# Turned probabilities: where the split into four transfers stands, at the store or at the load

### What does this kernel compute?

```python
sim = jnp.einsum('bcn,bcm->bnm', q, k) * tc ** (-0.5)
attn = jax.nn.softmax(sim, axis=-1)
ctx = jnp.einsum('bnm,bcm->bcn', attn, v)
out = _proj(ctx, o_w, o_g, o_b)      # 1x1 conv to 512 channels, affine, ReLU; then x + out
```

### What was edited?

The scratch tensor in DRAM is laid out by key row first. The store of a chunk becomes four transfers, each of 32 partitions of `probs` (each partition 4 pieces of 1 KB); the load becomes one transfer, 4 KB contiguous per partition. The counts of the semaphores follow.

```diff
-        probs_dram = nc.dram_tensor("probs_scratch", (2, NCH, NQ, P, KT * QUAD), F32, kind="Internal").ap()
+        probs_dram = nc.dram_tensor("probs_scratch", (2, NCH, P, NQ, KT * QUAD), F32, kind="Internal").ap()
...
             def store_turned(t, parity, c):
                 sp.wait_ge(turned, START + t * NCH + c + 1)
-                sp.dma_start(probs_dram[parity, c].rearrange("r p f -> p r f"),
-                             probs[:, c].rearrange("p (r f) -> p r f", r=NQ)).then_inc(turn_stored[c], 16)
+                for a in range(NQ):
+                    sp.dma_start(probs_dram[parity, c, :, a].rearrange("(r j) f -> j r f", j=QUAD),
+                                 probs[a * QUAD:(a + 1) * QUAD, c].rearrange("j (r f) -> j r f", r=NQ))\
+                        .then_inc(turn_stored[c], 16)
 
             def load_turned(t, parity, c):
                 sp.wait_ge(pt_split, START + t * NCH + c - 1)
                 sp.sem_inc(raw_free, 1)
-                sp.wait_ge(turn_stored[c], START + t * 16 + 16)
-                for r in range(NQ):
-                    sp.dma_start(pt_raw[r * QUAD:(r + 1) * QUAD, c % 2].rearrange("i a m j -> i a (m j)"),
-                                 probs_dram[parity, c, r].rearrange("(a i) f -> i a f", i=QUAD))\
-                        .then_inc(pt_in[c], 16)
+                sp.wait_ge(turn_stored[c], START + t * (16 * NQ) + 16 * NQ)
+                sp.dma_start(pt_raw[:, c % 2].rearrange("p a m j -> p (a m j)"),
+                             probs_dram[parity, c].rearrange("p a f -> p (a f)")).then_inc(pt_in[c], 16)
...
-                act.wait_ge(pt_in[c], t * (16 * NQ) + 16 * NQ)
+                act.wait_ge(pt_in[c], t * 16 + 16)
...
-                    dve.wait_ge(turn_stored[j // 2 + 1], START + t * 16)
+                    dve.wait_ge(turn_stored[j // 2 + 1], START + t * (16 * NQ))
```

More of the change, by code:

```diff
@@ L1023, in turn @@
                     if c == 0:
-                        dve.wait_ge(turn_stored[0], START + t * 16)
+                        dve.wait_ge(turn_stored[0], START + t * (16 * NQ))
                     else:
@@ L1107, in attend @@
                         for c in range(NCH):
-                            dve.wait_ge(turn_stored[c], START + (b + 1) * (NT * 16))
+                            dve.wait_ge(turn_stored[c], START + (b + 1) * (NT * 16 * NQ))
                         coefficients(b + 1)
```

### What did one profiled run look like?

The page is one execution under the profiler, slowest core; times in us unless marked ns, Lnnn a source line. Parts: engine busy times, 40 slices in busy tenths (PEclk is TensorE's granted clock), DMA queues, the critical chain, the costliest instruction groups (busy, mean ns, idle before and its releaser), DMA issues.

```text
span 2200.7 us, 31229 instructions
## 1 busy us (share of the span) xinstructions
PE 1963.7 (89%) x9656; PEld 1636.2 (74%) x9656; DVE 1189.7 (54%) x2244; ACT 883.1 (40%) x1282; POOL 889.7 (40%) x516
## 2 busy tenths in 40 slices
PE   0689989898989989898968999989898989898986
PEld 0568878787877878787756787778787878787875
DVE  5986655555454545454549665545454544444451
ACT  0553333434343434343447333443343433434343
POOL 0245433434343434344334552343343434433443
PEclk9999999999999999999979999999999999999998
DMA  6022155657575766666663222656566665657574
GB/s 217 20 77 76 53 167 178 200 172 224 172 228 174 213 193 190 193 197 186 207 219 121 82 91 79 193 169 207 173 197 184 183 183 169 188 165 216 162 217 135
DMA packets 358314, 366.98 MB, mean 167 GB/s; under 512 B 25600, under 2 KB 324864, under 8 KB 358272
## 3 DMA queue, kind: packets, MB, share of 16 engines
q1 hardware_dynamic: 358272, 366.46, 54.9%
HBM read 206.97 MB, written 159.38 MB: 166 GB/s over the span
## 4 chain that ended last, share of the span: by engine, by line
PE 44%; issue 19%; POOL 14%; DMA 8%; DVE 6%; SPq 4%; ACT 3%; POOLq 0%; DVEq 0%; ACTq 0%
PE ps L715 28%; POOL pt_lo L289 12%; PE ps L782 11%; PE ps L783 5%; DMA pt_raw<-probs_scratch 3%; DMA x_res<-in_x_dram 2%; DVE x_blk L907 2%; DMA probs_scratch<-probs 2%; DMA out_dram<-y_out 2%; SPq L406 2%; POOL y_out L247 1%; DVE bn_part L1241 1%; DVE max_part L1235 1%; ACT probs L589 1%; ACT y_out L616 1%
## 5 line engine op out<-in xcount | busy, mean ns | idle before, releaser
L289 POOL TENSOR_TENSOR pt_lo<-pt_raw,pt_hi 128x1024 fp32r<-128x1024 f32 x256 | 612.6, 2393 | 762.5 <-ACT pt_hi L596 762.5
L782 PE MATMUL ps<-v_hl,pt_hi 128*128 128x512 f32 x2048 | 733.7, 401 | 18.4 <-POOL pt_lo L289 18.3
L596 ACT CAST pt_hi<-pt_raw 128x1024 fp32r<-128x1024 f32 x256 | 268.5, 1049 | 786.1 <-DMA pt_raw<-probs_scratch 772.8
L783 PE MATMUL ps<-v_hl,pt_lo 128*128 128x256 f32 x2048 | 577.3, 282 | 0.0
L1016 DVE TENSOR_SCALAR_CACHE_REDUCE probs<-ps 128x512 f32<-128x512 f32 x512 | 346.7, 690 | 314.2 <-PE ps L715 252.3
L715 PE MATMUL ps<-k_hi,q_hi 128*128 128x512 f32 x1024 | 424.3, 414 | 99.8 <-DVE probs L1016 93.1
L1027 DVE STREAM_TRANSPOSE probs<-probs 128x1024 f32<-128x1024 f32 x256 | 318.9, 1246 | 315.8 <-ACT probs L589 300.1
L782 PEld LDWEIGHTS ps<-v_hl,pt_hi 128*128 128x128 f32 x2048 | 387.7, 189 | 118.6 <-issue 12.9
L715 PE MATMUL ps<-k_lo,q_hi 128*128 128x512 f32 x1024 | 412.4, 403 | 0.0
L715 PE MATMUL ps<-k_hi,q_lo 128*128 128x512 f32 x1024 | 411.2, 402 | 0.0
L783 PEld LDWEIGHTS ps<-v_hl,pt_lo 128*128 128x128 f32 x2048 | 389.6, 190 | 2.4
(11 more groups left out here) (126 smaller groups left out, 2146.6 us busy)
## 6 DMA issues: line engine op xcount, KB each, us to landing
probs_scratch<-probs SPq DMA_DIRECT2D x256, 512.0 KB, 3.7
pt_raw<-probs_scratch SPq DMA_DIRECT2D x1024, 128.0 KB, 2.8
x_res<-in_x_dram SPq DMA_DIRECT2D x96, 256.0 KB, 3.3
x_img<-in_x_dram SPq DMA_DIRECT2D x16, 1024.0 KB, 10.7
out_dram<-y_out SPq DMA_DIRECT2D x64, 256.0 KB, 4.6
x_blk<-in_x_dram SPq DMA_DIRECT2D x28, 512.0 KB, 3.7
q_scratch<-lin SPq DMA_DIRECT2D x32, 256.0 KB, 2.0
q_raw<-q_scratch SPq DMA_DIRECT2D x64, 128.0 KB, 2.8
```

The lines of the kernel that those rows point to most:

```text
L289: nc.gpsimd.tensor_tensor(pt_lo[:, c].rearrange("p m (a j) -> p m a j", a=NQ), pt_raw[:, c % 2].rearrange("p a m j -> p m a j"), pt_hi[:, ...
L596: nc.scalar.copy(pt_hi[:, c].rearrange("p m (a j) -> p m a j", a=NQ), pt_raw[:, c % 2].rearrange("p a m j -> p m a j")).then_inc(pt_hi_don ...
L782: nc.tensor.matmul(bank, pt_hi[:, c, k], v_hl[:, m], start=(m == 0), stop=False)
L783: last = nc.tensor.matmul(bank[:, 0:TC], pt_lo[:, c, k], v_hl[:, m, 0:TC], start=False, stop=(m == NT - 1))
```

### How long did it take before?

| | before |
|---|---|
| time, median of 3 runs | 2203.85 us (2202.83 to 2204.41) |
| profiled execution, its own time | 2202.49 us |
| its span | 2200.7 us |
| PE busy | 1963.7 us (89%) |
| DVE busy | 1189.7 us (54%) |
| ACT busy | 883.1 us (40%) |
| POOL busy | 889.7 us (40%) |
| DMA, share of 16 engines' span | 54.9%, 358272 packets |
| probs_scratch<-probs | 256 issues of 512 KB, median 3.7 us to landing |
| pt_raw<-probs_scratch | 1024 issues of 128 KB, median 2.8 us to landing |

### What did the forecast say?

The prediction took TensorE to bound the attention stage, stopping for long only at block ends. +8 us at 14 block ends and -6 us from the merged load gave +2 us, 2206 us, within 2190 to 2224 us.

### Did it help?

The edit cost 0.84% of the run time.

The changed kernel takes 2221.15 us (median of 4 runs, 2218.64 to 2223.59) against 2203.45 us (2202.83 to 2204.41) of the kernel before: a ratio of 1.0084, 95% interval 1.0067 to 1.0102, slower by 17.7 us. The profiled execution has a span of 2221.8 us, 21.1 us more than before.

A forecast was written before the change was run, and what follows sets the result against it.

The forecast's parts named there:

- near tie of the forecast: Whole kernel: +2 us, to 2206 us; chances 0.30 faster, 0.36 within 0.2%, 0.34 slower.
- path that the prediction priced: Whole kernel: output transfer lands no later, 10 us back, 2194 us; or full 2.8 us at 14 ends, 2237 us, unlikely.
- the later issue is half eaten by a shorter queue: Block ends: second output transfer issued 2.8 us later, lands about 0.6 us later; +8 us over 14 ends.
- the merged load pays 6 us at the first and last tile of an image: Image's first and last tiles: load 1.4 us shorter, chunks sooner; -6 us, within the 18.3 us of pt_lo waits.
- inside a block TensorE hardly waits, so nothing is lost there: Inside blocks: TensorE hardly waits, so sooner chunks pay mainly at each image's first and last tile; no size of its own.

### Why was the prediction right and wrong?

Forecast were 2206 us, a loss of 2 us as the sum of +8 us at the block ends and -6 us of gains elsewhere. Measured was 2221.15 us against 2203.45 us, +17.7 us. The place and the mechanism of the loss were right; its term was put at half its size, and the term of the gains had the wrong sign. The near tie of the forecast was wrong, and that 2221 us still lies within its range of 2190 to 2224 us comes from the width of the range: no path that the prediction priced leads there.

**Main cause, shown.** At the end of each block of four tiles the second store of the output stands in the sync engine's queue behind the stores of two turned chunks. With eight of their issues ahead of it and not two it is issued 2.63 us later and lands about 1.2 us later, read at one block end. ScalarE's fourth output slice, its last exponential, the last transpose and VectorE's first copy of the scores follow from it, and TensorE waits for that copy: 7.24 us per block end where it was 6.15, 15.4 us over 14 ends. With only these 28 of 256 chunks (two at each of 14 block ends) put back in the changed kernel, the loss fell from 0.84% to 0.18% (2211.27 against 2206.61 us). With only these 28 stores split in the kernel before, it was slower by 0.98% (2229.71 against 2206.61 us).

**Step: the later issue is half eaten by a shorter queue.** Predicted: the output store is issued 2.8 us later and lands 0.6 us later, 8 us over 14 ends. The issue was right (2.63 us), and so was the direction of the flight, the time from issue to landing (median 3.8 us, before 4.6). The term was mis-sized: the rise of the stall was 1.10 us, 15.4 us in all. The prediction had let the flight shrink from 5.4 to about 3.2 us; at the block end it was read from, ScalarE followed the issue of the store after 5.5 us before and 4.0 us after. Why the flight shrinks was argued there and is not shown by any run. The Trainium skill, "DMA: Bandwidth & Descriptors", section "Issuing engines are not separate DMA queues", says that a sequencer's time to initiate a DMA is usually small relative to the DMA itself. For one transfer the traces agree (in the changed kernel a median of 0.34 to 0.44 us of issue, and of 3.2 to 4.2 us to landing); six more issues in line ahead of a store that somebody waits for add up to 2.63 us, which is not small beside its flight of 4.0 us.

**Step: the merged load pays 6 us at the first and last tile of an image.** This failed. TensorE's waits for `pt_lo` stayed (18.3 and 18.1 us), the longest of them, one at the end of each image, rose by 1.2 us in sum, and the waits for the score copies at the image starts rose by 3.3 us, which the prediction had not counted at all: there VectorE waits for the turned chunk to land before it overwrites it, and the last of the four parts is issued late. At the last tile of the second image the loop did become faster: the second and third chunk follow at 3.18 and 3.56 us, before at 3.59 and 4.27 us. But the first chunk takes 8.7 us from the begin of its store to `pt_hi`, before 7.2 us. The load waits for the whole store by the program, so a store whose parts are issued one after the other delays it; that the saved load issues just repay this is a reading of these times, not a separate run.

**Step: inside a block TensorE hardly waits, so nothing is lost there.** Right for the change as made, but only because the load is merged. With the store split and the load left in four the kernel took 2317.47 us against 2206.61 us, with waits for the turned chunks or the queries in nearly every tile inside the blocks. The merged load is worth about 4% beside the split store: it is what keeps the inside of the blocks free.

The sum by what was measured: 15.4 + 3.3 + 1.2 = 19.9 us of longer stalls in the profiled execution. Other waits became shorter, so TensorE's idle time (span less busy time) grew by 16.3 us only, from 237.0 to 253.3 us. Its busy time grew by 4.8 us, from 1963.7 to 1968.5 us with the same 9656 matmuls, at a mean granted clock of 0.953 and not 0.964. Together that is the 21.1 us by which the span grew. How much of the 4.8 us is the lower clock stays open.

Two things were not separated. In the run with the 28 chunks put back, their load was put back along with their store. And with two of the output stores issued ahead of the turned chunks, the changed kernel took 2209.89 us and the kernel before 2207.58 us, but TensorE still waited 13.4 us more for the score copies in the changed one, and 23.1 us less for `pt_lo`: the split stores seem to have a price by their later landing too, which at the block ends hides behind the output stores.

### What carries over to other kernels?

In a queue that one engine fills in program order, count for each transfer that somebody waits for how many issues stand ahead of it: splitting another transfer moves it back by each added issue, here some 0.45 us each. Moving a split from the load to the store keeps the number of issues but not their order, and what lies between the two pays. When two chains are nearly equally long, as here, a delay on one is lost, while a gain on it comes back as waits for the other: the length of a stall is not a measure of what its removal would bring.

### What did the runs show that was not expected?

Taking half of TensorE's largest wait away (93.1 to 45.2 us, by issuing two output stores earlier in the kernel before) did not shorten the kernel: 2207.58 against 2205.49 us, with the waits for `pt_lo` and `q_lo` up from 24.9 to 78.4 us.

A single load of 512 KB with 4 KB per partition was no faster than four of 128 KB with 1 KB pieces: median 4.2 us to landing, while before a load's four issues took 1.85 us at a block end and each landed in 2.8 us (median), which makes an estimate of 4.2 us for the four. The DMA engines' busy share went only from 54.9% to 53.5%, with 259968 packets, before 358272.

After the stall at a block end TensorE does not restart at its full clock. In stretches of the changed kernel, where it resumes at 1588.90 (columns: window, its length, busy time and count of PE, PEld, DVE, ACT, POOL, granted clock, DMA share, GB/s):

```profile
1581.00:1583.00 2.00, 0.15 (x1) 0.00 (x0) 1.25 (x1) 0.51 (x2) 0.88 (x1) 1.00 0.98 271
...
1585.00:1587.00 2.00, 0.00 (x0) 0.00 (x0) 0.94 (x1) 1.23 (x3) 1.27 (x1) 0.50 1.04 362
...
1591.00:1593.00 2.00, 2.00 (x6) 1.52 (x6) 0.70 (x2) 0.57 (x1) 1.36 (x1) 0.50 0.88 256
1593.00:1595.00 2.00, 2.00 (x9) 1.58 (x8) 0.70 (x2) 0.19 (x1) 1.01 (x1) 0.77 0.23 94
1595.00:1597.00 2.00, 2.00 (x10) 1.66 (x9) 0.70 (x2) 0.87 (x1) 1.05 (x1) 1.00 0.88 280
```

And of the kernel before, where it resumes at 1574.91:

```profile
1576.00:1578.00 2.00, 2.00 (x6) 1.60 (x5) 0.69 (x4) 0.95 (x1) 0.71 (x1) 0.50 0.94 315
1578.00:1580.00 2.00, 2.00 (x9) 1.58 (x8) 1.00 (x3) 0.10 (x1) 1.83 (x1) 0.84 0.89 250
```

The granted clock falls to 0.50 (1.2 GHz) while TensorE idles, and stays there in the changed kernel until 1593, 4.1 us into its work, with 6 matmuls in 2 us and not 10, before it comes back to 1.00 (2.4 GHz). In the kernel before it is still 0.50 at 1578, 3.1 us into the work. So both kernels pay this price at the block end, and at this one the changed kernel pays it a little longer. What that adds to the loss was not separated.
